# First group norm of a time-mixing layer: PSUM banks per chunk, order of the tail, and where the feed-forward weights are split

### Which function is being tuned?

```python
def step(S, inps):
    rt, kt, vt, dt = inps
    kv = kt[..., :, None] * vt[..., None, :]
    o = jnp.einsum('bhk,bhkv->bhv', rt, S + u[None, :, :, None] * kv)
    S = dt[..., None] * S + kv
    return (S, o)
...
mean = jnp.mean(o, axis=-1, keepdims=True)
var = jnp.var(o, axis=-1, keepdims=True)
o = (o - mean) * jax.lax.rsqrt(var + EPS_GN) * gn_w + gn_b
o = (o * g.reshape(B, T, H, dk)).reshape(B, T, D)
x = x + o @ Wo
h2 = rms_norm(x, ln2_w)
x = x + jax.nn.gelu(h2 @ ffn_w1, approximate=False) @ ffn_w2
```

### What was edited?

Three things are moved. (1) Each chunk gets one bank for the centred values (`CENTRE_BANK`, also used by `wo` and read by `x1`) and one for the variance (`VAR_BANK`), taken from the banks that the columns use as those come free; the sums of a chunk get a bank by `SUM_BANK`, the last chunk's bank 3. The squares of chunks 0 to 2 run on ACT before the first logarithm, and the second norm of each chunk runs as square, logarithm, exponential in turn. (2) The last chunk's head product and bonus move from columns 27 and 31 to 25 and 27, the sum of chunk 2 from column 31 to 30, and the last column's product of k and v is made by DVE in PSUM instead of set aside for POOL; the sum of chunk 3 comes ahead of the first normalisation on DVE. (3) The split of the feed-forward weights moves into the columns: the high part by ACT at column 9, the low part by POOL at column 10, written over the weights themselves, where both were made by POOL between the gates of the tail.

```diff
-VAR_BANK = (3, 0, 2, 1)
+CENTRE_BANK, VAR_BANK, SUM_BANK = (1, 2, 6, 0), (4, 5, 7, 3), (0, 1, 0, 3)
+F_W_HI_AT, F_W_LO_AT = 9, 10
 SILU_FROM = 24
 MIXED = {"v": ("Wv", "mu_v"), "lora_a": ("wA", "mu_w"), "k": ("Wk", "mu_k"), "r": ("Wr", "mu_r"), "g": ("Wg", "mu_g")}
-PROJECT_AT = {0: [("r", 0)], 1: [("v", 1)], 24: [("g", 0)], 26: [("g", 1)], 27: [("head_ruk", 3)], 28: [("g", 2)], 30: [("g", 3)]}
+PROJECT_AT = {0: [("r", 0)], 1: [("v", 1)], 24: [("g", 0)], 25: [("head_ruk", 3)], 26: [("g", 1)], 28: [("g", 2)], 30: [("g", 3)]}
 COPY_AT = {1: [("r_copy", 0)], 25: [("g_silu", 0)], 26: [("gn_gates", 0)], 27: [("g_silu", 1)], 28: [("gn_gates", 1)], 29: [("g_silu", 2)], 30: [("gn_gates", 2)],
            31: [("g_silu", 3)]}
-RUK_AT, BONUS_AT, V_LO_AT = {22: 3}, {NR - 1: 3}, {}
...
+RUK_AT, BONUS_AT, V_LO_AT, SUM_AT = {22: 3}, {27: 3}, {}, {2 * DK - 1: 0, 3 * DK - 1: 1, NR - 2: 2}
...
-TAIL_PE = {NR - 1: [("gn_centred", 0)], NR + 1: [("gn_centred", 1), ("gn_var", 0), ("gn_var", 1), ("gn_centred", 2)]}
+TAIL_PE = {NR - 1: [("gn_centred", 0), ("gn_centred", 1)], NR: [("gn_centred", 2), ("gn_var", 0)]}
...
-    return q < NR and q % DK in (3, 7)
+    return q < NR - 1 and q % DK in (3, 7)
...
+        with nc.sbuf_tensor("f_w_hi", [P, 2 * N], f32r) as F_W_HI:
+            pass
...
-        f_w_parts = over_arena("f_w_parts", WD_AT, 2 * 2 * F, f32r).rearrange("p (s k) -> p s k", s=2)
...
+        f_w_parts = [F_W_HI[:], over_arena("f_w_lo", at + wa_at["w1"][0], 2 * F, f32r)]
...
             def gn_centred(i):
+                if i < LAST:
+                    pe.wait_ge(*(upto("bonus", LAST), column("scan{}", NR - 5), column("scan{}", NR - 2))[i])
                 pe.wait_ge(*upto("o", i))
-                pe.wait_ge(*column("scan{}", NR - NCH + i))
-                mm(half(1, i), C("gn_centre"), ch(O, i), start=True, stop=True).then_inc(*done("gn_centred", i))
+                mm(bank(CENTRE_BANK[i]), C("gn_centre"), ch(O, i), start=True, stop=True).then_inc(*done("gn_centred", i))
 
             def gn_var(i):
                 pe.wait_ge(*upto("gn_sq", i))
-                pe.wait_ge(*(upto("g_silu", LAST) if i == 0 else column("scan{}", NR - 1) if i == 2 else upto("o", LAST - 1 + i // 2)))
+                pe.wait_ge(*(upto("o", LAST) if i == LAST else column("scan{}", (NR - 4, NR - 3, NR - 1)[i])))
                 mm(bank(VAR_BANK[i]), C("gn_mean"), ch(T1, i), start=True, stop=True).then_inc(*done("gn_var", i))
 
             def wo_b(i):
 
                 pe.wait_ge(*upto("gn_b_gate", i))
                 pe.wait_ge(*upto("gn_scaled", i))
-                mm(half(1, i), W("Wo"), ch(V, i), start=True, stop=False).then_inc(*done("wo_b", i))
+                mm(bank(CENTRE_BANK[i]), W("Wo"), ch(V, i), start=True, stop=False).then_inc(*done("wo_b", i))
 
             def wo(i):
                 pe.wait_ge(*upto("gn_gate", i))
-                mm(half(1, i), W("Wo"), ch(O, i), start=False, stop=True).then_inc(*done("wo", i))
+                mm(bank(CENTRE_BANK[i]), W("Wo"), ch(O, i), start=False, stop=True).then_inc(*done("wo", i))
...
                         if r % DK < 4:
-                            pe.wait_ge(*upto("bonus", i))
+                            pe.wait_ge(*(upto("bonus", i) if i < LAST else upto("g_silu", LAST)))
                         a = cst_at["reduce"][0] + (v % 2) * 32
                         j = 32 * (v // 2)
-                        mm(bank(i % 2, j, j + 32), cst[:, a:a + 32], PR[:, r % 8, :], start=(r % DK < 4), stop=(r % DK >= 4)).then_inc(*done(f"reduce{v}", i))
+                        mm(bank(SUM_BANK[i], j, j + 32), cst[:, a:a + 32], PR[:, r % 8, :], start=(r % DK < 4), stop=(r % DK >= 4)).then_inc(*done(f"reduce{v}", i))
                 for name, i in TAIL_PE.get(q, ()):
                     tail[name](i)
 
+            gn_var(1)
+            gn_centred(3)
             gn_var(2)
-            gn_centred(3)
             wo_b(0)
+            wo(0)
             gn_var(3)
-            wo(0)
             wo_b(1)
             wo(1)
             ms_c(0)
             wo_b(2)
             wo(2)
+            ms_c(1)
             wo_b(3)
-            ms_c(1)
             wo(3)
             ms_c(2)
             ms_c(3)
...
+                    elif f:
+                        pe.wait_ge(*upto("f_x_hi", (f + 1) // 2))
...
+                if q == F_W_HI_AT:
+                    act.wait_ge(wa_loaded, 16)
+                    A(f_w_parts[0], wA[:, wa_at["w1"][0]:wa_at["w1"][0] + 2 * F], ACT.Copy).then_inc(*done("f_w_hi"))
             nc.scalar.preload_act_table_set("natural_log_exp_and_others")
 
+            def gn_sq(i):
+                square_of("gn_sq", bank(CENTRE_BANK[i]), T1, ["gn_centred"], i)
+
             def gn_rsqrt(i):
-                square_of("gn_sq", half(1, i), T1, ["gn_centred"], i)
                 act.wait_ge(*upto("gn_var", i))
                 A(ch(T1, i), bank(VAR_BANK[i]), ACT.Ln, bias=col("eps5")).then_inc(*done("gn_ln", i))
                 act.wait_ge(*upto("gn_ln", i))
@@ -1368,18 +1385,17 @@
                 act.wait_ge(*upto("lnC", i))
                 A(b, b, ACT.Exp, scale=-0.5).then_inc(*done("rsC", i))
 
+            for i in range(LAST):
+                gn_sq(i)
             gn_rsqrt(0)
             gn_gates(LAST)
-            for i in range(1, NCH):
-                gn_rsqrt(i)
-            sq_c(0)
-            rsqrt_c(0)
-            sq_c(1)
-            rsqrt_c(1)
-            sq_c(2)
-            sq_c(3)
-            rsqrt_c(2)
-            rsqrt_c(3)
+            gn_rsqrt(1)
+            gn_sq(LAST)
+            gn_rsqrt(2)
+            gn_rsqrt(LAST)
+            for i in range(NCH):
+                sq_c(i)
+                rsqrt_c(i)
...
                 dve.wait_ge(*upto(f"reduce{ORDER[-1]}", i))
-                tt(ch(O, i), bank(i % 2), ch(BONUS, i), ALU.add).then_inc(*done("o", i))
+                tt(ch(O, i), bank(SUM_BANK[i]), ch(BONUS, i), ALU.add).then_inc(*done("o", i))
...
-                if i and q % DK == DK - 1:
-                    o(i - 1)
+                if q in SUM_AT:
+                    o(SUM_AT[q])
...
             gn_scaled(0)
+            o(LAST)
             gn_norm(0)
             gn_scaled(1)
-            o(LAST)
             gn_norm(1)
+            x1(0)
             gn_scaled(2)
             gn_norm(2)
-            x1(0)
+            x1(1)
             gn_scaled(3)
             gn_norm(3)
-            x1(1)
             norm_c(0)
             x1(2)
+            norm_c(1)
             x1(3)
-            for i in range(1, NCH):
-                norm_c(i)
+            norm_c(2)
+            norm_c(3)
...
+                if q == F_W_LO_AT:
+                    pool.wait_ge(*upto("f_w_hi"))
+                    nc.gpsimd.tensor_tensor(f_w_parts[1], wA[:, wa_at["w1"][0]:wa_at["w1"][0] + 2 * F], f_w_parts[0].bitcast(f32), ALU.subtract).then_inc(*done("f_w_lo"))
 
             def gn_gate(i):
                 pool.wait_ge(*upto("gn_norm", i))
                 pool.wait_ge(*upto("gn_w_gate", i))
                 mul(ch(O, i), ch(O, i), ch(G, i)).then_inc(*done("gn_gate", i))
 
-            gn_gate(0)
-            pool.wait_ge(*upto("reduce7", NCH - 1))
-            nc.gpsimd.tensor_scalar(f_w_parts[:, 0, :], w, 1.0, None, ALU.mult).then_inc(*done("f_w_hi"))
-            gn_gate(1)
-            gn_gate(2)
-            pool.wait_ge(*upto("f_w_hi"))
-            nc.gpsimd.tensor_tensor(f_w_parts[:, 1, :], w, f_w_parts[:, 0, :].bitcast(f32), ALU.subtract).then_inc(*done("f_w_lo"))
-            gn_gate(3)
+            for i in range(NCH):
+                gn_gate(i)
```

More of the change, by code:

```diff
@@ L250, in sequences @@
                 pool.append(kv_name(q + KV_AHEAD))
-            if i and k == DK - 1:
-                dve.append(("o", i - 1))
+            if q in SUM_AT:
+                dve.append(("o", SUM_AT[q]))
+            if q == F_W_HI_AT:
+                act.append(("f_w_hi", 0))
+            if q == F_W_LO_AT:
+                pool.append(("f_w_lo", 0))
         if q >= LAG_R and (q - LAG_R) % 4 == 0:
@@ L255, in sequences @@
         pe += TAIL_PE.get(q, [])
-    gn_rs = lambda i: [(s, i) for s in ("gn_sq", "gn_ln", "gn_rs", "gn_rs2")]
-    gn_norm = lambda i: [(s, i) for s in ("gn_scaled", "gn_err", "gn_norm")]
-    wo, rs_c = (lambda i: [("wo_b", i), ("wo", i)]), (lambda i: [("lnC", i), ("rsC", i)])
+    gn_rs = lambda i: [(s, i) for s in ("gn_ln", "gn_rs", "gn_rs2")]
+    gn_norm = lambda i: [(s, i) for s in ("gn_err", "gn_norm")]
+    wo, rs_c = (lambda i: [("wo_b", i), ("wo", i)]), (lambda i: [("sqC", i), ("lnC", i), ("rsC", i)])
     norm_c = lambda i: [("normC", i), ("f_x_hi", i)]
[L260 to L264, removed]
+    add(pe, [("gn_var", 1), ("gn_centred", 3), ("gn_var", 2)], wo(0), [("gn_var", 3)], wo(1), one("msC"), wo(2), [("msC", 1)], wo(3), [("msC", 2), ("msC", 3)])
+    add(act, [("gn_sq", 0), ("gn_sq", 1), ("gn_sq", 2)], gn_rs(0), gates(LAST), gn_rs(1), [("gn_sq", 3)], gn_rs(2), gn_rs(3), *(rs_c(i) for i in range(NCH)))
```

(23 more changed lines are left out.)

### What does the profiler show before the change?

One profiled execution on the slowest core, in us unless ns is written; L12 is line 12 of the kernel. 1 busy time (PEld: TensorE's weight loads), 2 busy tenths in 40 slices (PEclk: granted clock), 3 DMA queues, 4 the chain that ended last, 5 costly groups with the idle time before them and its releaser, 6 DMA issues.

```text
span 644.0 us, 6685 instructions
## 1 busy us (share of the span) xinstructions
PE 560.7 (87%) x1872; PEld 313.7 (49%) x1872; DVE 512.8 (80%) x705; ACT 369.2 (57%) x621; POOL 403.0 (63%) x356
## 2 busy tenths in 40 slices
PE   6999986899899978897869778878877999999997
PEld 3443331376768522332323223324343677788885
DVE  1489993656879677899999999999995968866674
ACT  4843454687123398767755646665464477655553
POOL 0558874652000201399999999999976547766664
PEclk9899997999799998799998899999997999999999
DMA  7000000900120002222213233232223333534330
GB/s 259 0 1 1 2 0 0 393 23 2 66 67 1 1 1 71 68 80 67 82 49 104 91 93 97 99 118 82 83 82 115 110 122 108 164 117 142 111 116 17
DMA packets 23796, 51.59 MB, mean 80 GB/s; under 512 B 2896, under 2 KB 3184, under 8 KB 23248
## 3 DMA queue, kind: packets, MB, share of 16 engines
q1 hardware_dynamic: 23760, 51.17, 24.2%
HBM read 49.83 MB, written 1.33 MB: 79 GB/s over the span
## 4 chain that ended last, share of the span: by engine, by line
PE 42%; DVE 23%; POOL 12%; issue 12%; ACT 10%; DMA 1%; DVEq 0%; SPq 0%; POOLq 0%
PE ps L1166 19%; POOL arena L2114 10%; DVE arena L2034 9%; DVE arena L2009 4%; DVE arena L1759 2%; PE ps L1101 2%; PE ps L949 2%; PE ps L966 1%; PE ps L847 1%; PE ps L802 1%; PE ps L803 1%; PE ps L884 1%; ACT arena L1260 1%; PE ps L775 1%; PE ps L887 1%
## 5 line engine op out<-in xcount | busy, mean ns | idle before, releaser
L2114 POOL TENSOR_TENSOR arena<-arena 128x512 f32<-128x512 f32 x184 | 226.8, 1262 | 25.1 <-DVE arena L2034 16.0
L2034 DVE TENSOR_TENSOR_SCAN arena<-ps,carry,arena 128x512 f32<-128x512 f32 x128 | 156.3, 1260 | 0.0
L1101 PE MATMUL ps<-arena,core 128*128 128x512 f32 x256 | 129.3, 622 | 10.6 <-POOL arena L2114 9.7
L1585 ACT ACTIVATE ps<-arena,abase 128x512 f32<-128x512 f32 x128 | 88.3, 691 | 86.7 <-DVE arena L2034 86.7
L2268 POOL TENSOR_TENSOR h_lo<-arena,h_hi 128x512 fp32r<-128x512 f32 x68 | 88.5, 1303 | 56.8 <-ACT h_hi L1635 56.3
L1166 PE MATMUL ps<-x_parts,w_hi 128*128 128x512 f32 x272 | 106.2, 420 | 16.2 <-ACT arena L1619 14.0
L2009 DVE TENSOR_TENSOR arena<-ps,arena 128x1024 f32<-128x1024 f32 x64 | 76.5, 1196 | 3.0 <-PE ps L1206 3.0
L1101 PEld LDWEIGHTS ps<-arena,core 128*128 128x128 f32 x256 | 48.5, 197 | 60.2 <-POOL arena L2114 32.2
L2102 DVE TENSOR_TENSOR ps<-ps,arena 128x512 f32<-128x512 f32 x62 | 43.2, 696 | 39.2 <-PE ps L1166 32.8
L1166 PEld LDWEIGHTS ps<-x_parts,w_hi 128*128 128x128 f32 x272 | 51.4, 189 | 40.2 <-POOL arena L2114 13.6
L1649 ACT ACTIVATE arena<-ps 128x512 f32<-128x512 f32 x52 | 31.0, 597 | 41.7 <-PE ps L1166 41.5
(11 more groups left out here) (263 smaller groups left out, 998.4 us busy)
## 6 DMA issues: line engine op xcount, KB each, us to landing
arena<-c_rows SPq DMA_DIRECT2D x64, 256.0 KB, 3.2
arena<-weight_rows SPq DMA_DIRECT2D x64, 256.0 KB, 3.2
arena<-in_wB SPq DMA_DIRECT2D x2, 2048.0 KB, 12.5
arena<-in_wD SPq DMA_DIRECT2D x8, 384.0 KB, 4.2
arena<-in_cstB SPq DMA_DIRECT2D x1, 1368.0 KB, 5.8
wC<-in_wC SPq DMA_DIRECT2D x1, 1056.0 KB, 17.9
x<-in_x SPq DMA_DIRECT2D x4, 256.0 KB, 4.8
arena<-slot_rows SPq DMA_DIRECT2D x4, 256.0 KB, 3.6
```

Source lines behind the costliest of these rows:

```text
L1101: mm(bank(c + 2 * (i % 2)), CORE_("eye"), PRC[:, (2 * q + c) % PR_RING, :], start=False, stop=(n == NS - 1)).then_inc(*done(f"y{n}_{c}", i))
L1585: A(bank(6 + c), ch(DTG[:, c, :], i), ACT.Exp, scale=ABASE[:, c * NS + n:c * NS + n + 1]).then_inc(*done(f"dec{n}_{c}", i))
L2034: nc.vector.tensor_tensor_scan(ST[:, k % ST_RING, :], bank(6 + c), DBU[:, (2 * q + c) % DBU_RING, :], CARRY[:, k:k + 1], ALU.mult, ALU.add ...
L2114: mul = lambda o, a, b: nc.gpsimd.tensor_tensor(o, a, b, ALU.mult)
```

### How long did it take before?

| what | value |
|---|---|
| median of 3 runs | 643.87 us (643.57 to 648.42) |
| profiled execution: own time / span | 645.76 us / 644.0 us |
| mean granted TensorE clock | 0.964 |
| PE busy | 560.7 us (87%) |
| DVE busy | 512.8 us (80%) |
| POOL busy | 403.0 us (63%) |
| ACT busy | 369.2 us (57%) |
| last column scan ends | 97.89 us |
| `gn_ln` of chunk 0 starts | 103.27 us |
| `gn_rs2` of chunk 3 ends | 118.74 us |
| last `rsC` ends, GELU table load, first GELU | 129.39, 129.41, 130.70 us |

### What was predicted before the run?

The prediction saw no full engine before the first GELU, but a chain of short hand-overs with ACT on most of it. Tail -7.8 us and columns +1.0 us summed to -6.8 us, or 637.0 us, range 634.0 to 640.5.

### What happened to the run time?

Change in run time: -0.54%.

| | before | after |
|---|---|---|
| median of 15 runs | 644.3 us (642.91 to 648.42) | 642.0 us (639.35 to 642.68) |
| ratio, 95% interval | | 0.9946 (0.9930 to 0.9961) |
| profiled execution: own time / span | 645.76 / 644.0 us | 641.08 / 639.3 us |
| scan of column 3 starts | 41.36 us | 39.95 us |
| scan of column 31 starts | 96.61 us | 100.65 us |

The ratio is a gain of 0.54%, or 3.5 us of 644 (2.5 to 4.5). It takes in all 15 runs of each kernel, whose means are 645.0 and 641.5 us; the two medians alone lie 2.3 us apart. The prediction was a gain of 6.9 us, and its range ended at 640.5 us.

The account below looks back on a forecast made before the run.

Parts of the forecast that it names:

- tail term: Between the last column scans and the first GELU: the GELU table load would start 7.8 us earlier.
- first norms: After the columns: ACT squares three centred chunks in a row, then runs without a gap, ending 9.6 us earlier.
- second norms: Before the GELU table load: four norms strictly one after another, 12.4 us against 10.6, giving back 1.8 us.
- columns term: In the columns: POOL's low weight part and work moved to DVE together cost 1.0 us.
- stall: Before chunk 1's last set-aside product in the columns: about 2 us, half made good later by DVE idle time.
- end of the columns: Ahead of the last scan: POOL loses a product, DVE takes it, the bonus and a sum; even to +0.5 us.
- slow case: Columns and tail: column stall whole and spreading (3 us), clock at 0.50 through the tail; near 646 us.
- rival case: Columns and tail: stall stays whole, spreads to 3 us, and some seven tail matmuls cost 1 us extra; near 646 us.

### Why was the prediction wrong?

The forecast was 637.0 us with a range of 634.0 to 640.5; the kernel took 642.0 us. It gained 0.54% (0.39 to 0.70), 3.5 us, where 6.9 us were forecast. The direction was right. The sum had two terms, and one failed.

**The main cause of the outcome** is that the change gives with one hand and takes with the other. The state recurrence runs in 32 steps, called columns, each ending in a scan on DVE; the "tail" is the stretch behind them. In the traces the stretch from the start of the last scan to the load of the GELU table shrank from 32.80 to 24.87 us (-7.93), and the stretch before it, from the scan of column 3 to the last, grew from 55.25 to 60.70 us (+5.45). The net is -2.48 us at the table load, and the rest of the program, in which the change adds only a wait before some of the feed-forward products, ran 0.8 us shorter.

**The tail term was right.** The forecast was that ACT, no longer sent from chunk to chunk, would run through the first norms without a gap, and that the strictly serial second norms would give back some of it: 7.8 us net. ACT took 9.59 us from the first logarithm (102.87) to the last square of the group norm (112.46), against 9.8 forecast and 15.47 before. Counted from the last scan, the first norms end 10.3 us earlier (9.6 forecast), and the second norms give back 2.4 (1.8 forecast): they took 13.1 us against 12.4, since the fourth ran its matmul at the lower clock (2.07 us instead of 1.13). So the 7.9 against 7.8 is closer than its parts, whose errors of 0.7 and 0.6 us cancel. Some 1.7 us of the gain are clock, which the forecast took as given without a price of its own. Before, pauses of PE of 3.23 and 3.95 us stood in front of matmuls at the lower clock, 1.91, 1.91 and 2.08 us each, where matmuls of the same shapes now took 1.10, 1.02 and 1.12; that is 2.7 us, less the 0.95 lost at the last one. The sum of these differences is an estimate.

**The step that failed** is the columns term: "about 2 us of stall, half of it made good later by idle time on DVE", and "even to +0.5 us" for the end of the columns. It was set at +1.0 us and is +5.45: 2.0 of stall, 1.55 of clock, 1.54 of the head product and 0.35 at the end. Part by part:

- The stall itself, 2.0 us, was sized right: POOL spends 2.38 us on the low part of the weights one step ahead of the set-aside product of column 15, and the scan of that column waits 2.04 us. With the same work two columns later the wait is gone and the last scan starts 3.6 us earlier (638.1 us).
- Nothing of it was made good. In an execution with this stall in which the clock stayed up, every scan from column 15 to 31 came 1.97 to 2.00 us later than in a version without the stall. DVE waits in the columns for PE and POOL, and these wait for products and scans further up; that the whole round slips with one scan is read from these waits and fits the constant delay. With both parts of the weights made by POOL before the columns, where it sat idle for 11.3 us, the kernel took 637.4 us. The stall was not a term to be halved but a delay of a closed loop.
- The stall made PE pause for 2.48 us, and the mean granted clock behind it was 0.68 and 0.54 in the next 2.5 and 2.0 us, that is, the lower level, 1.2 GHz, for part of each. That cost 1.55 us more: 1.33 from column 15 to 19 and 0.2 to column 23. The forecast had no price for it; its slow case had the low clock in the tail alone. With part of the pause filled by repeated products the clock stayed at 1.00 and columns 15 to 19 took 9.32 us instead of 10.65; there the clock fell at the next pause, in front of the head product, and the kernel took 641.0 us.
- The head product of the last chunk (the product of r, u and k summed over each head, which the bonus needs), moved from column 27 to 25, was not priced at all. On PE it stands before the reductions of that column and waits 1.94 us for the sum of chunk 1, whose bank it takes; the reductions wait with it. Columns 23 to 27 take 9.54 us with it at column 25, 8.84 at column 26, and 8.00 back at column 27. The forecast counted the moves on DVE and did not ask what the moved matmul waits for.
- The work that DVE took over at the end of the columns was sized right: with the two other losses undone the last scan stood 0.61 us behind that of the kernel before (up to 0.5 forecast). In the changed kernel itself columns 27 to 31 lost 0.35 us.

The part of the change that moves the weight split is a loss by itself: put alone on the kernel before, it made the kernel 0.52% slower (648.3 us; the kernel before took 645.2 beside it), and the tail got nothing for it: apart from the last reductions, which ran at the lower clock in that execution, the stretches of the tail agree within 0.05 us.

The rival case of the forecast, that the stall stays whole and spreads to 3 us and that the clock stays low through the tail, came true in its first half only: stall and clock cost the columns 3.6 us, and in the tail the clock was at 1.00 from 101 to 112 us.

The Trainium skill, page "TensorE: Matmul & The Clock Gate", section "Part 1: The HAM clock gate", says that the clock is the lower one by default and is released by activity, and that the number of slow matmuls at the start of one kernel differs between its runs. The traces agree that executions differ, here for pauses in the middle: with the weight split put alone on the kernel before, the clock fell behind a pause of 2.45 us in front of the reductions, and in an execution of another version it did not behind a pause of 2.45 us in the same place.

With the weights made before the columns, the head product back at column 27, and the second norms overlapped on ACT with the sums of chunks 2 and 3 together on DVE, the kernel took 633.5 us, ratio 0.9824 (0.9799 to 0.9849) to the kernel before. Overlapping the four second norms of 3 us each, which the forecast had as serial, was worth 2.2 us there. The first try at it, in which DVE added the last chunk's product with Wo only after a norm that it could have left for later, was worth nothing.

### What carries over to other kernels?

Filling an engine's spare time was free here only where the filler did not stand, in that engine's queue, just ahead of something that another engine takes next; find the place by the idle row with the longest wait, or put it behind the hand-over instead of ahead of it. In a loop in which the engines wait for each other in turn, do not take a delay as absorbed by the idle time seen in it: count it in full, and add what the pause may do to TensorE's clock. When an instruction is moved earlier, ask for each thing that it waits for when that is ready, and what stands behind it in the queue. And before a step of less than 1 us in a trace is put down to an edit, look whether the same matmuls ran at the same clock.

### What did the runs show of the hardware?

- A pause of PE of about 2 us made the lower clock possible, not certain. In front of the reductions at column 15 it fell behind pauses of 2.48, 2.45 and 2.45 us in three versions, and behind 2.45 us in a fourth it did not. After 1.94 us in front of the head product it fell in one version and stayed up in four. After 1.90 us in front of the last mean product that product took 2.07, 2.02, 1.92, 1.57, 1.51 and 1.38 us in six versions and 1.12 in a seventh.
- A fall cost 1.6 us in the columns, both times (18.62 us instead of 17.05 from column 15 to 23, 11.12 instead of 9.54 from 23 to 27), and up to 0.95 us at the last mean product.
- Timing from one scan to another repeats to 0.05 us between executions and kernels wherever the instructions and the clock are the same, so that a step of 0.6 us can be seen in one trace; the whole program varies by 3.3 us over 15 runs of the changed kernel (639.35 to 642.68). A difference under 1% between two such kernels was better read here from the trace of the stretch than from medians.
